# A plan of its own for layer 0 of a two-layer graph network, and its degree tables made on VectorE alone

## What was changed

Layer 0 gets a plan of its own: 272 counted tiles in 11 groups with a window of 5 steps, and so 512 gathered tiles in 64 steps. The 32 tiles from 272 to 304 are gathered in layer 0 and counted in layer 1, so some set-up is done for them twice. Layer 1 keeps its 304 tiles, 13 groups and 60 steps. For the degrees VectorE now makes a one-hot of the high part for both source and destination, and ScalarE's two kinds of instructions for them (L834, L844) are gone with their semaphores.

```diff
-GROUP_PANELS = ((1, 1, 6),) * 9 + ((0, 2, 6), (0, 4, 4)) * 2
-WINDOW = 4
+GROUP_PANELS = (((1, 1, 6),) * 7 + ((1, 3, 4),) * 2 + ((0, 4, 4),) * 2,
+                ((1, 1, 6),) * 9 + ((0, 2, 6), (0, 4, 4)) * 2)
+WINDOW = (5, 4)
...
-        oh_hi = sb("oh_hi", [P, TABS, 4, NT], BF16)
-        past_hi = sb("past_hi", [P, TABS, 4, NT + 1], BF16)
-        below_hi = sb("below_hi", [P, 2, 4], F32)
+        oh_hi = sb("oh_hi", [P, TABS, 2, 4, NT], BF16)
...
-        iota_lo = sb("iota_lo", [P, P], BF16)
...
-            def past(e):
-
-
-                if e < HU:
-                    act.wait_ge(below_ready, e + 1)
-                    wait_count(act, hist_done, e - TABS + 1)
-                    for t in range(QUAD):
-                        last = act.activation(past_hi[:, e % TABS, t, :], iota_code[:, 0:NT + 1], ACT.Sign,
-                                              bias=below_hi[:, e % 2, t:t + 1])
-                    last.then_inc(past_ready, 1)
-                below(e + 1)
...
             def degrees(e, st):
-                pe.wait_ge(past_ready, e + 1)
...
                 for t in range(QUAD):
                     for s in range(2):
-                        high = past_hi[:, b, t, :] if s else oh_hi[:, b, t, :]
-                        last = pe.matmul(HISTB[k][:, NT:2 * NT + 1] if s else HISTB[k][:, 0:NT], oh_lo[:, b, s, t, :], high,
+                        last = pe.matmul(HISTB[k][:, s, :], oh_lo[:, b, s, t, :], oh_hi[:, b, s, t, :],
                                          start=(opens and s + t == 0), stop=(t == QUAD - 1), skip_group_check=True)
...
             def degree_one_hots(e, t):
                 wait_count(dve, hist_done, e - TABS + 1)
-                b = e % TABS
-                for o, io, w, part in ((oh_lo[:, b, 0, :, :], row_lo, P, 0), (oh_hi[:, b, :, :], row_hi, NT, 1),
-                                       (oh_lo[:, b, 1, :, :], row_lo, P, 2)):
-                    last = v.tensor_tensor(
-                        o, io.unsqueeze(1).to_broadcast([P, QUAD, w]),
-                        lohi_t[:, part, t:t + QUAD].unsqueeze(2).to_broadcast([P, QUAD, w]), ALU.is_equal)
+                for s in range(2):
+                    for o, io, w, part in ((oh_lo, row_lo, P, 0), (oh_hi, row_hi, NT, 1)):
+                        last = v.tensor_tensor(
+                            o[:, e % TABS, s, :, :], io.unsqueeze(1).to_broadcast([P, QUAD, w]),
+                            lohi_t[:, 2 * s + part, t:t + QUAD].unsqueeze(2).to_broadcast([P, QUAD, w]),
+                            ALU.is_equal)
                 last.then_inc(hist_ready, 1)
...
             def src_one_hots(u, t):
-                v.tensor_tensor(oh_lo[:, e % TABS, 0, :, :], iota_lo[:, :].unsqueeze(1).to_broadcast([P, QUAD, P]),
+                v.tensor_tensor(oh_lo[:, e % TABS, 0, :, :], iota_code[:, 0:P].unsqueeze(1).to_broadcast([P, QUAD, P]),
```

More of the change, by code:

```diff
@@ L52, in wait_count, with dense_plan @@
         eng.wait_ge(sem, count)
-def dense_plan():
+def dense_plan(group_panels):
     first, tile = [], 0
@@ L62, in dense_plan @@
     groups, used = [], [0, 0, 0]
-    for counts in GROUP_PANELS:
+    for counts in group_panels:
         units, slot = [], 0
@@ L77, in dense_plan @@
         groups.append(units)
-    return tile, groups
+    return QUAD * sum(len(units) for units in groups), groups
 def in_pairs(eng, tiles, body):
@@ L111, in gnn_kernel @@
     assert IT == NT and NT % 2 == 1 and NT % SEVEN == 0 and D == 2 * P and NE <= P
[L112 to L116, removed]
+    plans = [dense_plan(g) for g in GROUP_PANELS]
+    TD, groups = [p[0] for p in plans], [p[1] for p in plans]
+    TE, TC = TD
+    ST = [(ET - n) // GROUP for n in TD]
+    ND = [len(g) for g in groups]
+    assert TC == sum(m * n for m, n in PANEL_TILES) and TE >= sum(m * n for m, n in PANEL_TILES[:2])
+    for L in range(2):
+        assert ST[L] * GROUP + TD[L] == ET and WINDOW[L] * (ND[L] + 1) < ST[L] and NT <= ST[L] and ST[L] % 2 == 0
+    QROW0 = TE // QUAD
+    QOFF = [0, (TC - TE) // QUAD]
     CODES = SPAN * NT
@@ L120, in gnn_kernel, with panel_adds @@
     SLICES = DC * NT
[L123 to L147, removed]
+    units_at, slices_at, first_unit, first_panel, panels_by = [], [], [], [], []
+    for L in range(2):
+        W = WINDOW[L]
+        at = [[] for _ in range(ST[L])]
+        slices = [(0, 0, 0)] * ST[L]
+        for w, units in enumerate(groups[L]):
+            for u, unit in enumerate(units):
+                at[W * w + u * W // len(units)].append((w,) + unit)
+            for k in range(W):
+                slices[W * (w + 1) + k] = (w, SLICES * k // W, SLICES * (k + 1) // W)
+        units_at.append(at)
+        slices_at.append(slices)
+        first_unit.append([sum(len(units) for units in at[:st]) for st in range(ST[L])])
+        first_panel.append([sum(last for units in at[:st] for unit in units for _, _, _, _, last in unit[2])
+                            for st in range(ST[L])])
+        panels_by.append([PANELS * (w + 1) for w in range(ND[L])])
+    NPAN = [PANELS * n for n in ND]
+    STEP0, TILE0, PAN0, GRP0 = [0, ST[0]], [0, TE], [0, NPAN[0]], [0, ND[0]]
+    def panel_adds(L, st):
+        w, k = st // WINDOW[L] - 2, st % WINDOW[L]
+        return [(w, ADDS * k + j) for j in range(ADDS)] if 0 <= w < ND[L] and ADDS * k < PANELS else []
     acc_sparse, acc_dense, acc_final = [], [], []
@@ L154, in gnn_kernel @@
         acc_dense.append([])
-        for st in range(ST + 2):
+        for st in range(ST[L] + 2):
             if st > 1:
@@ L158, in gnn_kernel @@
                 acc_sparse[L].append(a)
-            a += len(panel_adds(st))
-            if len(acc_dense[L]) == st // WINDOW - 2 and st % WINDOW == PANELS // ADDS - 1:
+            a += len(panel_adds(L, st))
+            if len(acc_dense[L]) == st // WINDOW[L] - 2 and st % WINDOW[L] == PANELS // ADDS - 1:
                 acc_dense[L].append(a)
         acc_final.append(a)
-    hist_first = [sum(WINS + len(units_at[k]) for k in range(st)) for st in range(ST)]
-    HU = WINS * ST + NU
+    hist_first = [sum(WINS + len(units_at[0][k]) for k in range(st)) for st in range(ST[0])]
     hist_tiles = []
-    for st in range(ST):
-        hist_tiles += [TD + GROUP * st] + [unit[1] for unit in units_at[st]] + [TD + GROUP * st + QUAD]
-    assert len(hist_tiles) == HU
+    for st in range(ST[0]):
+        hist_tiles += [TE + GROUP * st] + [unit[1] for unit in units_at[0][st]] + [TE + GROUP * st + QUAD]
+    HU = len(hist_tiles)
+    assert HU * QUAD == ET
     FULL = EDGES // ROW
@@ L201, in gnn_kernel @@
         idx_t = sb("idx_t", [P, ET], I32)
-        rel_t = sb("rel_t", [P, ET - TD], BF16)
-        code_t = sb("code_t", [P, TD], F32)
+        rel_t = sb("rel_t", [P, ET - TE], BF16)
+        code_t = sb("code_t", [P, TC], F32)
         codes3 = sb("codes", [P, 3, CODES], BF16)
@@ L241, in gnn_kernel @@
         DB = banks[4:6]
-        HISTB = [bank[:, DC * P:DC * P + 2 * NT + 1] for bank in DB]
+        HISTB = [bank[:, DC * P:DC * P + 2 * NT].rearrange("p (s n) -> p s n", s=2) for bank in DB]
         BB = [[banks[k] for k in ks] for ks in ((6, 7), (6, 7, 2))]
@@ L710, in layer @@
             def layer(L, table):
-                for t in range(ET - TD):
+                for t in range(ET - TD[L]):
                     half, k = t // GROUP % 2, t % GROUP
                     if k % 2 == 0:
-                        wait_count(pool, pairs_done, ((ET - TD) * L + t) // 2 - GROUP + 1)
+                        wait_count(pool, pairs_done, (GROUP * STEP0[L] + t) // 2 - GROUP + 1)
                     pool.indirect_dma_start(
                         out=gath[:, half, k, :], out_offset=None, in_=table,
-                        in_offset=bass.IndirectOffsetOnAxis(ap=idx_t[:, TD + t:TD + t + 1], axis=0),
+                        in_offset=bass.IndirectOffsetOnAxis(ap=idx_t[:, TD[L] + t:TD[L] + t + 1], axis=0),
                     ).then_inc(gath_full[half * GROUP + k], 16)
@@ L827, in turned_x @@
                                ACT.Copy).then_inc(xT_ready, 1)
-            def below(e):
-                if e < HU:
-                    t = hist_tiles[e]
-                    act.activation(below_hi[:, e % 2, :], lohi_t[:, 3, t:t + QUAD], ACT.Copy, scale=-1.0, bias=-0.5
-                                   ).then_inc(below_ready, 1)
-            def past(e):
-                if e < HU:
-                    act.wait_ge(below_ready, e + 1)
-                    wait_count(act, hist_done, e - TABS + 1)
-                    for t in range(QUAD):
-                        last = act.activation(past_hi[:, e % TABS, t, :], iota_code[:, 0:NT + 1], ACT.Sign,
-                                              bias=below_hi[:, e % 2, t:t + 1])
-                    last.then_inc(past_ready, 1)
-                below(e + 1)
             def keep_panels(L, st):
-                p = NPAN * L + first_panel[st]
-                code = TD * L + QUAD * first_unit[st]
```

(89 more changed lines are left out.)

88 lines of the change are left out of this document (43 added, 45 removed).

## What the kernel has to compute

```python
def _L0_gnn_ref(x, edge_index, weight, bias):
    src, dst = (edge_index[0], edge_index[1])
    summed = jax.ops.segment_sum(x[src], dst, num_segments=n)
    deg = jax.ops.segment_sum(jnp.ones_like(src, dtype=x.dtype), dst, num_segments=n)
    agg = summed / jnp.maximum(deg, 1.0)[:, None]
    out = jnp.concatenate([x, agg], axis=-1) @ weight
    out = out / jnp.linalg.norm(out, axis=-1, keepdims=True)
    return out + bias

def _forward(feats, ...):                       # layer 1
    deg_out = jnp.clip(jax.ops.segment_sum(ones, src, num_segments=n), 1.0)
    deg_in = jnp.clip(jax.ops.segment_sum(ones, dst, num_segments=n), 1.0)
    h = feats * jax.lax.rsqrt(deg_out)[:, None]
    m = jax.ops.segment_sum(h[src], dst, num_segments=n) * jax.lax.rsqrt(deg_in)[:, None]
    ...
# x: (6250, 256) f32; 100000 edges sorted by dst
x = _layernorm(x + _L0_gnn_ref(x, edge_index, L0_gnn_weight, L0_gnn_bias), axis=-1)
x = _layernorm(x + _L1_gnn_ref(x, ..., src, dst), axis=-1)
```

## The kernel as it stood

| what | value |
|---|---|
| time, median of 3 (lowest to highest) | 2219.83 us (2217.14 to 2222.46) |
| the profiled execution, its time and its span | 2217.09 us, 2215.1 us |
| busy over the span: PE, DVE, ACT, POOL | 85%, 55%, 37%, 58% |
| gathers of layer 0: first and last start | 20.1 us, 721.4 us |
| stretch 300 to 346.5 us (46.50 us) of layer 0: busy PE, DVE, ACT, POOL | 45.35, 35.52, 26.23, 30.03 us |
| granted TensorE clock in that stretch | 1.00 |

### One profiled run, no edit

The page is one execution under the profiler, slowest core; times in us unless marked ns, Lnnn a source line. Parts: engine busy times, 40 slices in busy tenths (PEclk is TensorE's granted clock), DMA queues, the critical chain, the costliest instruction groups (busy, mean ns, idle before and its releaser), DMA issues.

```text
span 2215.1 us, 50791 instructions
## 1 busy us (share of the span) xinstructions
PE 1884.2 (85%) x15088; PEld 1544.3 (70%) x15088; DVE 1218.8 (55%) x3648; ACT 820.7 (37%) x2550; POOL 1284.3 (58%) x1352
## 2 busy tenths in 40 slices
PE   2899999999997637999999999877628999999757
PEld 1688888888885423888888888646527778878535
DVE  5877777777775593455555544226713333333295
ACT  3555555555542551222222222023342222222227
POOL 3666666666667526777777777736754444444300
PEclk7899999999999877999999999978859999999959
DMA  5443443444446024434444433622138865476763
GB/s 184 129 127 114 128 126 115 128 127 123 129 113 222 8 87 132 114 113 114 113 116 113 116 113 113 213 77 48 46 75 265 251 212 178 134 235 193 232 202 117
DMA packets 217131, 304.40 MB, mean 137 GB/s; under 512 B 46418, under 2 KB 164233, under 8 KB 216956
## 3 DMA queue, kind: packets, MB, share of 16 engines
q0 software_dynamic: 58576, 146.85, 23.0%
q1 hardware_dynamic: 103388, 101.82, 14.7%
q10 hardware_dynamic: 54992, 53.49, 8.0%
HBM read 289.58 MB, written 57.83 MB: 157 GB/s over the span
## 4 chain that ended last, share of the span: by engine, by line
PE 64%; DVE 10%; DMA 9%; issue 7%; POOL 4%; ACT 4%; DVEq 1%; SPq 1%; another core or an unknown queue 0%; POOLq 0%; ACTq 0%
PE bank L1141 25%; DMA acc<-x_scratch,acc 6%; PE bank L1178 5%; PE bank L1350 5%; PE bank L1160 5%; PE bank L1108 4%; PE bank L1341 4%; PE bank L1164 4%; POOL gath L715 3%; PE bank L1239 3%; PE bank L1093 3%; ACT past_hi L844 2%; DVE Y L1959 1%; PE bank L1124 1%; DVE oh_lo L1531 1%
## 5 line engine op out<-in xcount | busy, mean ns | idle before, releaser
L1141 PE MATMUL bank<-Y,X 128*128 128x128 f32 x5096 | 625.9, 277 | 0.0
L1141 PEld LDWEIGHTS bank<-Y,X 128*128 128x128 f32 x5096 | 609.3, 192 | 19.6 <-issue 2.5
L715 POOL DMA_INDIRECT gath<-in_x_dram,idx_t x480 | 464.4, 967 | 253.6 <-issue 127.7
L715 POOL DMA_INDIRECT gath<-h_scratch,idx_t x480 | 476.3, 992 | 184.5 <-issue 139.2
L861 ACT ACTIVATE Y<-bank 128x400 f32<-128x400 f32 (+1 forms) x416 | 184.1, 494 | 444.2 <-PE bank L1164 444.0
L1531 DVE TENSOR_TENSOR oh_lo<-bank,lohi_t 128x512 bf16<-128x512 f32 x392 | 264.6, 680 | 0.2 <-DVE flag_s L1503 0.2
L844 ACT ACTIVATE past_hi<-iota_code,below_hi 128x50 bf16<-128x50 f16 x784 | 198.5, 324 | 155.4 <-PE bank L1124 149.7
L1564 DVE TENSOR_TENSOR acc<-acc,bank 128x256 f32 x240 | 100.9, 421 | 267.8 <-issue 250.8
L997 ACT ACTIVATE acc<-bank,acc 128x128 f32<-128x128 f32 x388 | 111.4, 368 | 328.7 <-PE bank L1341 317.3
L806 POOL DMA_INDIRECT y_scratch<-acc x96 | 97.6, 1017 | 217.0 <-DVE acc L1936 210.9
L1552 DVE TENSOR_SCALAR codes<-iota_code,code_t 128x784 bf16<-128x784 f16 x456 | 174.0, 433 | 76.7 <-PE bank L1164 76.5
(11 more groups left out here) (253 smaller groups left out, 2602.4 us busy)
## 6 DMA issues: line engine op xcount, KB each, us to landing
acc<-in_L_gnn_w_dram SPq DMA_DIRECT2D x101, 512.0 KB
acc<-in_L_gnn_w_dram ACTq DMA_DIRECT2D x96, 512.0 KB
y_scratch<-bias_s ACTq DMA_DIRECT2D x49, 256.0 KB
y_scratch<-bias_s SPq DMA_DIRECT2D x98, 128.0 KB
Y<-y_scratch SPq DMA_DIRECT2D x14, 896.0 KB, 12.8
acc<-in_L_gnn_b_dram ACTq DMA_DIRECT2D x96, 128.0 KB
gath<-in_x_dram,idx_t POOLq DMA_INDIRECT x480, 2.9
gath<-h_scratch,idx_t POOLq DMA_INDIRECT x480, 2.9
```

What stands on the lines that cost most here:

```text
L715: pool.indirect_dma_start(out=gath[:, half, k, :], out_offset=None, in_=table, in_offset=bass.IndirectOffsetOnAxis(ap=idx_t[:, TD + t:TD + ...
L1141: last = pe.matmul(DB[w % 2][:, c * P:(c + 1) * P], X[:, h, c * P:(c + 1) * P], panel[:, w % 2, h, :], start=(L == 1 and h == 0), stop=(h ...
```

## Measured

The kernel now needs 1.4% less time.

The changed kernel takes 2188.63 us (median of 4 runs, 2185.96 to 2192.03); the kernel before took 2220.97 us in the 4 runs compared with it. The ratio is 0.9858, with a 95% interval of 0.9839 to 0.9877: 1.4% faster, 32.3 us between the medians. The forecast was 2185 us, with 2167 to 2208 us as the range.

A forecast was written before the change was run, and what follows sets the result against it. The prediction took layer 0 to be bound by TensorE, with VectorE staying narrowly ahead. TensorE's 51 us less, 10 us of stalls and 6 us of lead and set-up gave about -35 us: 2185 us, range 2167 to 2208 us.

The forecast's parts named there:

- What TensorE saves: TensorE in layer 0: products and counted tiles removed, gathered tiles added, about 51 us less work.
- The product: TensorE, layer 0: each product has two records of 0.124 us; 392 records removed, 48.6 us.
- counted tiles: TensorE, layer 0: 32 tiles removed, each priced at one record's 0.336 us, 10.8 us in all.
- sums of gathered tiles: TensorE, layer 0: four added steps, 16 records of 0.068 us each; 4.4 us of 8.6 us with the placing.
- their placing: TensorE, layer 0: four added steps, 8 records of 0.133 us each; 4.3 us of 8.6 us with the sums.
- the 10 us for stalls: TensorE, layer 0: 10 us allowed for stalls where a step with two units bunches its tables.
- The price of a new one-hot: VectorE: 0.27 us for each of 196 new one-hots, 53 us.
- VectorE's load: VectorE, five-step window of layer 0: about 45 us against about 52 us of TensorE, so narrowly ahead.
- Lead and set-up: Before layer 0's first products: a lead one step longer and doubled set-up, some 6 us more.
- The step that failed: Gathers in a window of layer 0: 40 of about 1 us each, claimed to stay under TensorE's time.
- The sum: Layer 0 in all, layer 1 unchanged: -51 + 10 + 6, about -35 us.
- The rival: Layer 0: VectorE's program-order waits persist, TensorE waits 1.2 us in 64 steps, about 2245 us; slower by over 0.2%: chance 0.11.

## Afterwards

### Why the prediction was right

**Forecast and outcome.** 2185 us with a range of 2167 to 2208 us was forecast, 2188.6 us was measured, 32.3 us less than before. The mechanism of the forecast holds: layer 0 was bound by TensorE, and the new plan takes work off it. The main cause of the gain is that layer 0 multiplies 11 groups with X instead of 13, where each group is 98 products: the stretch from its first to its last product took 555.6 us instead of 601.1 us. The lead before it grew from 89.4 to 94.6 us, and the end piece behind it, up to the end of the layer, from 46.0 to 53.2 us. With the new plan alone, and ScalarE still making its tables, layer 0 ended at 703.6 us, as in the changed kernel (703.4 us), and at 736.5 us before. With the new tables alone it ended at 736.4 us, and the kernel took 0.9999 of the time before.

**What TensorE saves.** The forecast said 51 us, and its busy time in layer 0 (from 40 us on) fell by 39.5 us, from 639.3 to 599.8 us. The product was priced too high: 0.124 us a record, from the busy time of its line divided by its count. The line's busy time in layer 0 went from 315.6 to 271.2 us, 44.4 us for 392 records or 0.113 us each. The span of a matmul in a trace is 0.278 us, much longer than the distance to the next, so the end of each burst lies over the next line's work and is counted in the line's busy time; a burst of 26 records takes 2.90 us, 0.112 us each. This fits "Trainium Kernel Development and Optimization" in the Trainium skill, under Performance Expectations, which calls matmul busy time a bad metric for how close a kernel is to roofline, because matmuls are pipelined; the page speaks of roofline and not of the price of one matmul.

Counted instead from each matmul's start to the next one's start (or to its own end where that comes first), the lines add up to the fall: products 42.5 us less, counted tiles 11.8 us less (10.8 were reckoned), degree tables 2.0 us less, sums of gathered tiles 13.3 us more (4.4 were reckoned), their placing 3.7 us more (4.3 were reckoned). So the second error was the sums. Of their 13.3 us, 6.3 fall in the end piece, with 80 records there before and after: near the end of the layer these matmuls stand apart, waiting for their rows.

**VectorE and the 10 us for stalls.** The price of a new one-hot, 0.27 us, and VectorE's load, 45 us of a window, were nearly right: it was busy 479.8 of 555.6 us, or 43.6 us of a window of 50.5. The 10 us of stalls given for it were not paid. With VectorE making the tables in the old plan, the kernel took 2217.79 against 2217.77 us; in the new plan layer 0 ended at 703.4 us with VectorE's tables and at 703.6 us with ScalarE's. VectorE had been waiting 60.3 us for code buffers, and it merely waited less, 14.7 us. TensorE's waits for one-hots did exist: 15.7 us in the stretch with products before, 19.4 us in the changed kernel, 10.7 us in the new plan with ScalarE's tables. Those 8.7 us did not move the end of the layer. That the gathers, level with TensorE there, hid them is likely, but no run shows it.

**Lead and set-up.** 6 us were reckoned for one more step ahead of the first product and the doubled set-up; the first product started 5.2 us later (94.6 against 89.4 us). That agreement owes something to the clock: with the old plan and a granted clock of 0.96 in the lead instead of 0.71 the first product started at 86.7 us. Over all runs it started at 86.7 to 89.4 us with the old plan and at 94.5 to 95.3 us with the new one.

**The step that failed, inside a right forecast.** "The gathers, 40 of about 1 us per window, stay under it": only GpSimd's busy time per gather was taken, 0.95 us, and not the 0.30 us between one gather and the next, which the trace shows wherever a gather waited for nothing. They come every 1.256 us, 50.2 us of a window of 50.5 us. In the kernel before they had 93.8 us of waits for TensorE as room; the change used most of it from both ends, with less work for TensorE and 32 more gathers (40 us). With 48 of every 98 products left out of the changed kernel, layer 0 still ended at 706.4 us. With nearly half of its gathers left out instead, the stretch with products kept its 555.8 us, and only the end piece shrank, from 53.2 to 38.0 us. So the two streams are level: TensorE bounds the stretch with products, the gathers stand 3 us behind it, and the gathers bound the end piece down to 38 us. It grew by 7.2 us, a cost that the forecast did not have. With 208 products left out of the old plan, and not one more gather, it grew by 4.0 us as well: 34 of GpSimd's instructions fell into that end piece, 30 in the kernel before and 37 in the changed kernel, so the products had finished ahead of the gathers.

"DMA: Bandwidth & Descriptors" in the Trainium skill, in its section "SWDGE vs HWDGE vs iDMA", says that for a DMA issued from GpSimd a core of that engine computes the descriptors in software. The trace agrees as far as it goes: GpSimd is held for 0.95 us by every gather, and the gathers came every 1.26 us both in the stretch with a DMA share of 0.47 and in the end piece with 0.63.

**The sum.** By stretch it is 5.2 - 45.5 + 7.2 = -33.1 us for layer 0; by TensorE it is 39.5 us less busy time and 6.4 us more idle time (from 57.2 to 63.6 us), against 51 us less and 16 us more as forecast. That it came so close to -35 us is partly luck, since two errors nearly cancel: TensorE saved 11.5 us less than was reckoned, and its idle time grew by 9.6 us less. The rival, in which TensorE waits 1.2 us for its tables in each of 64 steps and the kernel takes 2245 us, did not come about: in the stretch with products TensorE was idle 21.8 us instead of 19.4 us.

**What stays open.** With ScalarE making the tables and the new plan the kernel took 2178.9 us, less than the 2188.6 us of the changed kernel, although their layers 0 end within 0.2 us. The intervals of the two ratios, each against its own runs of the kernel before, overlap (0.9789 to 0.9868 and 0.9839 to 0.9877), and no run isolates a cause in the later stages. There the profiled executions took 1470.9 us and 1486.9 us; the changed kernel with half its products, or half its gathers, left out in layer 0 took 1479.7 and 1475.9 us for the same later stages (on incomplete sums). So single executions of the same later work spread over some 11 us, as much as the difference to be explained.

### What to carry to other kernels

A stream of DMAs issued by one engine has a floor of its own: count its starts and take the distance from one start to the next where nothing is waited for, not the busy time of one. Moving work between a dense form and a gathered form trades one engine against that floor, and the waits of the gathers for the other engine say in advance how much of the trade is left: here 93.8 us of waits went to 26.5 us, of which 17.1 us were one wait before the steps began, and leaving out another 1056 product records gave nothing. Price a pipelined matmul by the length of a long burst divided by its count (0.112 us here), or by what its line's busy time loses when records are removed (0.113 us), since busy time over count (0.124 us) was about a tenth too high.

### What the runs showed that was not expected

- Nearly half of the products with X in layer 0 could be left out of the changed kernel without any gain (706.4 against 703.4 us), and nearly half of the gathers for 14.5 us only: both floors lie within some 3 us of each other in the stretch with products.
- Leaving 208 products out of the old plan, with no new step and no new gather, ended layer 0 at 698.7 us, only 4.7 us ahead of the changed kernel with 196 fewer. Its gathers still waited 53.3 us for TensorE from 60 to 720 us; from 60 to 700 us TensorE's idle time put down to VectorE's tables was 28.9 us (23.0 before).
- The 196 new one-hots on VectorE, up to 86% busy in the stretch, left the end of layer 0 where it was, to 0.2 us.
